# Issuing weight groups 2 to 4 and x behind the landing of weight group 1

### What is the reference?

```python
x = x + _L0_xattn_ref(_layernorm(x), ctx_1024, Wq, Wk, Wv, Wo, gq, gk)   # 16 heads of 128, q and k RMS-normed
x = x + _L0_attn_ref(_layernorm(x), ...)
x = x + _L0_ffn_ref(_layernorm(x), ...)
x = x + _L1_xattn_ref(_layernorm(x), ctx_1024, Wq, ..., Wk, bk, ...)      # 16 heads of 32, q and k layer-normed
x = x + _L1_attn_ref(_layernorm(x), ...)
x = x + _L1_ffn_ref(_layernorm(x), ...)
# per core: x is 64 x 512; first Wk is 256 x 2048 (4 groups of 512 columns), second Wk is 256 x 512
```

### Which lines change?

The issues of `x` and `l0x_g` move behind those of groups 2 to 4, and SyncE waits for group 1 to have landed before it issues any of these and what follows them.

```diff
                 load_ctx(0)
                 load_weights(0)
+
+                sp.wait_ge(k.loaded["l0x_wk0"], 16)
+                for g in range(1, NG):
+                    load_weights(g)
                 k.load(sp, "x")
                 k.load(sp, "l0x_g")
-                for g in range(1, NG):
-                    load_weights(g)
                 k.load(sp, "l1x_wk")
                 k.load(sp, "l1x_bk")
                 for q in range(1, len(quarters)):
```

### What did one profiled run look like?

One profiled execution on the slowest core, in us unless ns is written; L12 is line 12 of the kernel. 1 busy time (PEld: TensorE's weight loads), 2 busy tenths in 40 slices (PEclk: granted clock), 3 DMA queues, 4 the chain that ended last, 5 costly groups with the idle time before them and its releaser, 6 DMA issues. The chain is left out here.

```text
span 537.6 us, 6053 instructions; the slowest of 8 cores (525.7 to 537.6 us)
## 1 busy us (share of the span) xinstructions
PE 386.9 (72%) x2280; PEld 269.0 (50%) x2280; DVE 307.7 (57%) x606; ACT 189.1 (35%) x301; POOL 59.7 (11%) x42
## 2 busy tenths in 40 slices
PE   0699999599998684394567879676058999857223
PEld 0375877378887433153343444343045888834112
DVE  1772668555562304416638799875964656443665
ACT  2342464345552011030104567563144454401030
POOL 0300012200000000101005243220502000000000
PEclk9989999789999986686576587665558999997555
DMA  7992000499302920599977288605006800020000
GB/s 149 266 324 111 1 1 0 150 320 335 136 0 57 333 87 0 195 307 294 289 219 203 87 277 277 226 1 194 4 1 207 328 2 1 0 69 0 1 1 10
DMA packets 11349, 73.44 MB, mean 137 GB/s; under 512 B 2088, under 2 KB 3624, under 8 KB 6136
## 3 DMA queue, kind: packets, MB, share of 16 engines
q1 hardware_dynamic: 11320, 73.06, 42.9%
HBM read 72.92 MB, written 0.13 MB: 136 GB/s over the span
## 5 line engine op out<-in xcount | busy, mean ns | idle before, releaser
L380 PE MATMUL ps_keys<-sb_kn_w_hi,sb_ctxT_hi 128*128 128x512 f32 x80 | 34.3, 428 | 18.6 <-DVE sb_kn_w_lo L467 13.0
L818 PE MATMUL ps_att_mean<-sb_ctxK_hi,sb_att_pT_hi 128*128 128x256 f32 x128 | 37.6, 293 | 3.4 <-DVE sb_att_pT_lo L872 3.4
L1442 DVE SCALAR_TENSOR_TENSOR sb_l1f_part_q<-sb_l1f_part,sb_l1f_part_top 128x2048 bf16<-128x2048 f32 x8 | 36.2, 4525 | 1.6 <-ACT sb_l1f_part L1409 1.6
L818 PE MATMUL ps_att_mean<-sb_ctxK_lo,sb_att_pT_hi 128*128 128x256 f32 x128 | 36.0, 282 | 0.0
L818 PE MATMUL ps_att_mean<-sb_ctxK_hi,sb_att_pT_lo 128*128 128x256 f32 x128 | 36.0, 281 | 0.0
L1339 POOL TENSOR_TENSOR sb_l1f_part<-sb_l1f_part,sb_l1f_part_inverse 128x2048 f32<-128x2048 f32 x8 | 29.1, 3639 | 41.7 <-DVE sb_l1f_part_top L1065 41.7
L380 PE MATMUL ps_keys<-sb_kn_w_hi,sb_ctxT_lo 128*128 128x512 f32 x80 | 32.9, 411 | 0.0
L380 PE MATMUL ps_keys<-sb_kn_w_lo,sb_ctxT_hi 128*128 128x512 f32 x80 | 32.6, 407 | 0.0
L380 PE MATMUL ps_att_scores<-sb_ctxT_hi,sb_rows_hi 128*128 128x512 f32 (+1 forms) x64 | 28.4, 444 | 3.2 <-DVE sb_att_z L891 1.6
L673 DVE TENSOR_REDUCE sb_kn_ss<-sb_kn_squares 128x4 f32<-128x512 f32 x32 | 21.0, 681 | 15.8 <-ACT sb_kn_squares L590 15.7
L872 DVE TENSOR_TENSOR sb_att_pT_lo<-ps_att_pT,sb_att_pT_hi 128x512 fp32r<-128x512 f32 x32 | 20.6, 686 | 15.8 <-ACT sb_att_pT_hi L835 15.8
(11 more groups left out here) (442 smaller groups left out, 819.1 us busy)
## 6 DMA issues: line engine op xcount, KB each, us to landing
sb_l0f_up<-in_l0f_up SPq DMA_DIRECT2D x6, 1408.0 KB, 29.8
sb_l1f_part<-in_l1f_w SPq DMA_DIRECT2D x8, 1024.0 KB, 9.9
sb_l0f_wqk<-in_l0f_wqk SPq DMA_DIRECT2D x1, 5120.0 KB, 20.0
sb_l0f_down<-in_l0f_down SPq DMA_DIRECT2D x6, 704.0 KB
sb_l0x_wq<-in_l0x_wq SPq DMA_DIRECT2D x1, 4096.0 KB, 22.5
sb_l0x_wo<-in_l0x_wo SPq DMA_DIRECT2D x1, 4096.0 KB, 23.4
sb_l0a_w_gate<-in_l0a_w_gate SPq DMA_DIRECT2D x1, 4096.0 KB, 35.6
sb_l0f_wo<-in_l0f_wo SPq DMA_DIRECT2D x1, 4096.0 KB, 16.8
```

The costliest lines, as they stand in the source:

```text
L380: last = pe.matmul(out, lhsT, rhs, start=(n == 0), stop=(n == len(pairs) - 1))
L818: last = pe.matmul(ps_c[:, 0:C], lhsT, rhs, start=(t == 0 and i == 0), stop=(t == KT - 1 and i == len(pairs) - 1))
L1442: nv.scalar_tensor_tensor(in_blocks(quant[i % 2][:]), in_blocks(part_of(i)[:]), -127.0, over(tops[i % 2][:]), ALU.add, ALU.mult).then_inc( ...
```

### What were the times without the change?

| what | before |
|---|---|
| time, median of 3 (lowest, highest) | 541.67 us (539.96, 558.84) |
| profiled execution: its time, span of its slowest core | 539.33 us, 537.6 us |
| spans of the eight cores | 525.7 to 537.6 us |
| PE busy, share of the span | 386.9 us, 72% |
| DVE busy | 307.7 us, 57% |
| first stage, issue of the first context quarter, weight group 1, x, group 2 | 0.80, 1.55, 2.18, 3.46 us |
| issue of the second layer's weights, its bias, context quarters 2 to 4 | 7.10, 9.37, 11.62 us on |
| DMA, mean over the span | 137 GB/s |

### What did the forecast say?

The prediction took TensorE's last first-stage stop, waiting for VectorE's split of the second layer's key weights, to set the end. That stop ends 4.8 us later, so 541.7 + 4.8 = 546.5 us, range 541.5 to 551.5.

### Faster or slower?

New time over old: 1.0109, so slower.

The changed kernel took 546.9 us in the median of 20 runs (542.36 to 551.36) against 541.2 us for the kernel before (20 runs). The ratio is 1.0109, with a 95% interval of 1.0082 to 1.0135, so it is slower by some 4.4 to 7.3 us. The profiled execution took 545.46 us; its slowest core spans 543.8 us, and the mean of the eight spans is 537.1 us against 532.3 us.

A forecast was written before the change was run, and what follows sets the result against it.

The forecast's parts named there:

- TensorE's last stop in the first stage ends later: First stage, before the key products: TensorE's wait for VectorE's split of the second layer's key weights ends at 32.1 us, 4.8 us later.
- Group 1 lands sooner, and that is worth nothing: First loads: group 1 lands at about 7.5 us instead of 10.5; TensorE starts about 3 us earlier but idles later anyway.
- The queues run dry, and group 4 is 1 to 2 us later: Loads of groups 2 to 4: issued 4 us later, queues dry about 2.5 us, group 4 at about 20.5 us instead of 19.15.
- x comes at 20 us, then 4.8 + 1.2 + 6.1 us lead to the end of the stop: VectorE, first stage: from x 4.8 us to group 3's low part, 1.2 us for it, 6.1 us to the split's end: 32.1 us.
- The order is the costlier part: Loads: x behind group 4 comes at about 20 us, before VectorE's low part and split, costing more than the later issue.
- Whatever moves the stop moves the end by as much: After the last stop at 27.32 us TensorE is busy without a gap, so moving that time moves the end equally.
- The strongest way to slower: Loads: group 1 lands only at 10 us, x at 24 to 26, TensorE restarts about 38; 553 us; slower by over 2%: 0.07.

### Why was the prediction right, and where it was not?

The prediction was 546.5 us from 541.7 us, a shift of 4.8 us, and the measured one is 5.7 us between the medians and 4.4 to 7.3 us by the interval. **The main cause, as forecast, is that TensorE's last stop in the first stage ends later**: 30.7 us instead of 25.3 us as a mean of the cores. VectorE is what holds it, through two things. The later issue lets the second layer's weights and bias land 1.3 to 2.4 us later: the mean removal, which waits for them, started at 21.6 us instead of 19.2 with the wait alone put behind x, and at 20.6 and 21.6 us in two traces of the changed kernel with the norm of x moved behind the split. The rest, 3 to 4 us, is x behind group 4: VectorE, which works in order, starts that removal only at 24.7 us. With the norm of x moved behind the split the stop ended 3.7 to 4.1 us sooner, and in the repeated timing the mean span of the cores fell from 540.4 to 537.1 us, against 533.0 us before the change.

*Group 1 lands sooner, and that is worth nothing.* Right, with the size a little off. Its copy starts 2.1 us sooner as a mean (6.8 against 8.9 us), not 3. The 3 us came from the slowest core, where group 1's copy started at 10.6 us, later than the mean.

*The queues run dry, and group 4 is 1 to 2 us later.* Right: 1.35 us as a mean, with 79 GB/s instead of 191 between 6 and 9 us. The Trainium skill, in "DMA: Bandwidth & Descriptors", under the rules for kernel authors, says to issue a transfer early and wait for it late, so that its fixed cost overlaps with work. The trace agrees: the wait put the start of all later transfers behind the landing of one, and the dry stretch (79 GB/s) is the price.

*x comes at 20 us, then 4.8 + 1.2 + 6.1 us lead to the end of the stop.* The chain was right, link by link without idle time. As a mean x was in use at 19.4 us, norm and gains took 4.2 us, the low part 1.1 us to the next start, the removal and split 6.0 us. So the stop ended at 30.7 us, 1.4 us before the forecast 32.1. The sum was off in its base by more: it set a typical x against the stop of the slowest core (27.3 us, where the mean is 25.3), so a shift of 4.8 us stood for one of 5.5.

*The order is the costlier part.* Right in the way that the prediction added it, on top of the wait: with the wait in place, the order of the loads or of VectorE's work moved the stop by 3.1 to 4.1 us, the wait in front of it by 1.3 to 2.4 us. Taken alone the order isn't costlier. With the order changed and no wait the kernel took 544.45 us (1.0054 of before) and with the wait alone 544.37 us (1.0046); these two add up to about the 1.0109 of both. In the traces the stop moved by only 1.5 us with the order alone. Without the wait group 4 landed 2.4 us sooner than before, and x with it at 15.6 us, so VectorE came to the removal at 20.7 us. A part of that is seen: with x and the 128 small pieces of l0x_g no longer in front, SyncE was done issuing groups 2 to 4 at 4.8 us instead of 6.5 us (mean of the cores), and up to 12 us 2.31 MB had moved instead of 1.93. What held the issue up before wasn't tried.

*Whatever moves the stop moves the end by as much.* This step failed, by 1.4 us. The end of the stage moved by 4.1 us for 5.5, because the half clock that had followed the stop on seven cores now fell in front of it. The two misses, 0.7 us too little for the stop and 1.4 us too much for its effect, offset each other in part, so it is in part luck that 4.8 us came so near. The rest up to 5.7 us comes from behind the first stage: the shift of 4.0 us at 288 us was 6.4 us behind the experts block and 4.8 us at the end of the spans. That growth isn't explained; the block's waits on loads vary by core and run, and the metric takes the slowest core.

*The strongest way to slower*, group 1 hardly sooner and x at 24 to 26 us on all cores, 553 us: it didn't come. One core of eight had x at 23.4 us, and its stop ended at 34.8 us.

### What carries over to other kernels?

Before you hold loads back to favour the first one, find the operand whose arrival ends the last wait of the stage; only its landing counts, and every load held back in front of it pays the dry stretch of the queues. In an engine that works in order, a small operand that it needs early (here 128 KB of x) belongs in front of the large ones, or its use belongs behind the work that others wait for. Take the base and the shift of a sum from the same cores, best from the mean of all.

### What did the runs show of the hardware?

What a later stop costs depends on where the half clock falls. In the kernel before, seven of eight cores ran 5 to 8 key products behind the last stop at 0.43 us each instead of 0.23, and took 64.5 to 64.8 us from the stop to the last key product; in the changed kernel none did, on eight of eight cores in both of its traces, and it took them 63.1 to 63.2 us, as these slow products came in front of the stop. So a stop that ended 5.5 us later moved the stage's end by 4.1 us. With the norm of x moved behind the split the stop ended 4 us sooner and the half clock was behind it again on six of eight cores (64.7 and 65.4 us as a mean for what took 63.1).

The granted clock has a further level in these traces. With the order of the loads changed and no wait, it stood at 0.81 on all four cores of one die from about 38 to 46 us, and the key products started every 0.26 us instead of every 0.23; from 54 us on it was 1.00 again, with TensorE as busy as before. From the stop to the last key product these cores took 65.3 us, against 63.1 us for two cores without such a stretch. What brought it on isn't shown.

The granted clock of the profile doesn't always tell the pace. On the changed kernel's slowest core it stands at 1.00 from 28 to 36 us, while the key products start every 0.43 us and take 0.63 us until 34.3 us, and then start every 0.23 us and take 0.39 us. The Trainium skill, in "TensorE: Matmul & The Clock Gate" under "What's actually happening", says that an array that has idled runs at 1.2 GHz and activity releases it to 2.4 GHz, and warns under "Seeing it yourself" that the clock events of a trace can be unreliable. This case agrees on both: the slow products follow a stop of 7.78 us, and the granted clock shown for them is 1.00.

Two transfers of 512 KB and 128 KB, issued in a row with others, land nearly together (x was in use 0.9 us behind the start of group 4's copy, as a mean, in the changed kernel and with the order alone), so here the small transfer behind the large ones was as late as they were.
